# A fused Mamba, FFN and attention block: GpSimd accumulates the states onto the scaled input, and two sum tiles become a fourth state slot and a fourth drive

### What does this kernel compute?

```python
def _selective_scan(u, delta, A, Bm, Cm, D_param):       # part 1: 256 channels, 32 states
    def step(h, inp):
        delta_t, B_t, C_t, u_t = inp
        dA = jnp.exp(delta_t[:, :, None] * A[None])
        dBu = (delta_t * u_t)[:, :, None] * B_t[:, None, :]
        h = dA * h + dBu
        y_t = jnp.einsum('bdn,bn->bd', h, C_t)
        return (h, y_t)
    ...
    return y + u * D_param[None, None, :]                # the skip

# part 3: 512 channels, 16 states
_, h = jax.lax.scan(step, init, (dA_l, dBu_l))
y = jnp.einsum('lbdn,bln->bdl', h, Cm)
y = y + hs * D[None, :, None]                            # the skip
y = y * _silu(gate)

x = _layernorm(x + _L0_attn_ref(...))     # part 1: scan
x = _layernorm(x + _L0_ffn_ref(...))      # part 2: FFN
x = _layernorm(x + _L1_attn_ref(...))     # part 3: Mamba block with a scan
x = _layernorm(x + _L1_ffn_ref(...))      # part 4: attention of 16 heads, then 16 experts
```

### What was edited?

For the chunks whose states GpSimd sums, ScalarE multiplies the input by the skip's weights in its own tile (`base`), and GpSimd adds every state onto that tile, the first included. VectorE's skip is left out there. In chunk 1 of layer 0, VectorE weighs all states, where GpSimd weighed every fourth. The two tiles that held the sums are gone; there are four slots and four drives. The next load of the input's tile waits for the turn to tokens (`tok_mm`) and no longer for the skip. All numbers of `RANKS` and of `EARLIER` are others, so that the order of the instructions changes on every engine.

```diff
-SCAN_BANKS, DRIVES, SLOTS, ROWS, PROBS = 3, 3, 3, 5, 4
+SCAN_BANKS, DRIVES, SLOTS, ROWS, PROBS = 3, 4, 4, 5, 4
...
+POOLED_FROM = 2, 1
+
 def by_tensor(c, layer):
-    return c == 0 or (c, layer) == (1, 0)
+    return c < POOLED_FROM[layer]

 def by_pool(c, layer, k):
-    return by_tensor(c, layer) and k % 4 == 2
+    return c == 0 and k % 4 == 2
...
-    "scans": {"dve": (-1.5, -1.5, -1.5, -1.5, -1.15, -1.35, -1.5, -1.35)},
+    "scans": {"dve": (-0.8, -0.6, -0.7, -1.3, -1.5, -1.5, 0.65, -1.2)},
...
+    "base0": {"act": (1.8, 0.45, 1.6, 0.3)},
+    "base1": {"act": (0.35, -1.35, -1.2, 0.7)},
...
-EARLIER = {'pe': 0.0, 'dve': 0.0, 'act': 0.1, 'pool': 0.4, 'sp': 0.3}
+EARLIER = {'pe': 0.1, 'dve': 0.0, 'act': 0.0, 'pool': 0.3, 'sp': 0.6}
...
-        sum0 = sb("sum0", [P, PAIR, T])
-        sum1 = sb("sum1", [P, PAIR, T])
...
         def sum_of(c, layer, half):
...
-            return (sum1 if layer else sum0)[:, :, 0:SIZES[c]]
+            return (hs[:, PAIR * half:PAIR * (half + 1), 0:SIZES[c]] if layer else x0s[c % 2][:, :, 0:SIZES[c]])
...
             def load_x(self, c):
                 e, x0 = self.e, x0s[c % 2]
-                e.wait_ge(skipped0, c - 2)
+                e.wait_ge(tok_mm, c - 2, 0)
...
+            def base(self, c, layer, half):
+                e, size = self.e, SIZES[c]
+                e.wait_ge(w_ready[layer], c, half)
+                if layer:
+                    e.wait_ge(halved, 0, 0)
+                    e.wait_ge(xdt_mm, c)
+                    e.wait_ge(xbc_mm, c)
+                    tile, weights = hs, half_d1
+                else:
+                    e.wait_ge(a_ready, 0)
+                    e.wait_ge(dbc_mm, c)
+                    tile, weights = x0s[c % 2], d0_plus1
+                for k in range(PAIR * half, PAIR * (half + 1)):
+                    done = self.activation(tile[:, k, 0:size], tile[:, k, 0:size], ACT.Copy, scale=weights[:, k:k + 1])
+                done.then_inc(based[layer].sem, 1)
...
             def gate_y(self, c):
                 e, size = self.e, SIZES[c]
-                e.wait_ge(skipped1, c)
+                if by_tensor(c, 1):
+                    e.wait_ge(skipped1, c)
+                else:
+                    wait_sum(e, c, 1, HALVES1 - 1)
...
             def add_up(self, g, c, layer, k):
                 e, (half, n) = self.e, part_of(layer, k)
-                if by_tensor(c, layer) or n == 0:
+                if by_tensor(c, layer):
                     return
+                if n == 0:
+                    e.wait_ge(based[layer], c - POOLED_FROM[layer], half)
+                else:
+                    e.wait_value(added, plan.add_of[c, layer, k - 1] + 1)
                 wait_weighed(e, g)
                 to = sum_of(c, layer, half)
...
-                self.tt(to, so_far, slot_of(c, layer, k), ALU.add).then_inc(added, 1)
+                self.tt(to, to, slot_of(c, layer, k), ALU.add).then_inc(added, 1)
```

More of the change, by code:

```diff
@@ L182 @@
     keep_busy = load = load_x = dbc = project_dt = softplus_abs = softplus_x = load_log = softplus_log = load_exp = softplus_min = softplus_sum = delta_x = chore = nothing
-    fetch = decay = drive = scan = weigh = carry = add_up = skip0 = skip1 = nothing
+    base = fetch = decay = drive = scan = weigh = carry = add_up = skip0 = skip1 = nothing
     to_tokens = norm_stats = norm_scale = to_channels = ffn_up = ffn_down = hs = nothing
@@ L249 @@
 RANKS = {
[L250 to L256, removed]
@@ L257 @@
-    "decays": {"act": (0.8, 1.65, 1.25, -0.3, 1.6, -0.65, 0.4, -0.4)},
-    "drives": {"pool": (-1.45, 0.95, 0.1, -1.1, -0.4, -1.5, -0.95, -1.5)},
-    "scans": {"dve": (-1.5, -1.5, -1.5, -1.5, -1.15, -1.35, -1.5, -1.35)},
[L260 to L277, removed]
@@ L278 @@
-    "sums": {"pe": (-0.05, 2.2, 2.5, 1.0), "dve": (-0.55, -0.0, -0.15, -0.85), "pool": (-0.7, 1.45, 2.7, 0.1),
-             "sp": (-0.2, 1.25, 0.55, -0.6)},
+    "first": {"pe": (-0.95, 1.95, -1.05, -0.2), "dve": (0.1, 1.3, 0.6, 1.5), "act": (-1.2, -0.35, 0.95, -0.2),
+              "pool": (-0.75, 0.55, -0.85, 0.85), "sp": (-0.4, 0.8, -1.0, 2.7)},
+    "second": {"pe": (2.85, 1.65, 2.95, 1.65), "dve": (2.8, 0.2, 2.6, 2.05), "act": (1.2, 2.7, 2.9, 2.75),
+               "pool": (2.4, 1.8, 2.95, 0.45)},
@@ new lines @@
+    "load_lane": {"sp": (-1.5,)},
+    "chore_lane": {"act": (0.85,)},
+    "fetches": {"sp": (2.4, -0.05, 0.55, 1.4, 2.45, 2.35, 1.2, -0.0)},
+    "decays": {"act": (1.7, 1.55, 0.6, 0.2, 2.1, 1.35, 2.55, 1.05)},
+    "drives": {"pool": (-0.95, -1.45, -1.5, -0.75, -0.65, -0.95, 0.8, 0.7)},
+    "scans": {"dve": (-0.8, -0.6, -0.7, -1.3, -1.5, -1.5, 0.65, -1.2)},
+    "weighs": {"dve": (2.8, 2.4, 1.35, 1.7, -0.8, -1.4, 2.4, -1.35),
+               "pool": (3.0, 2.95, 2.2, 2.4, 0.3, 1.05, 1.55, -0.6)},
@@ new lines @@
+    "carries": {"act": (0.5, 0.55, 0.7, 1.4, -0.95, 1.85, 0.25, -1.05)},
+    "adds": {"pe": (-1.1, -0.65, 0.5, -1.5, -0.15, -0.9, -0.45, 0.35),
+             "pool": (0.25, 1.0, 0.3, -1.25, -1.35, -1.35, -1.35, -0.8)},
+    "skips": {"dve": (2.45, 0.55, 0.0, 1.4, 2.45, -0.1, 2.45, 2.25)},
+    "base0": {"act": (1.8, 0.45, 1.6, 0.3)},
+    "base1": {"act": (0.35, -1.35, -1.2, 0.7)},
+    "into_heads": {"pe": (0.35, 0.35, 1.0, 0.6), "dve": (-0.45, 1.8, 0.15, 0.9), "act": (-0.35, 0.25, 1.25, 2.9),
+                   "pool": (-1.0, 0.0, 0.3, 1.75), "sp": (-0.55, 1.6, -0.1, 2.2)},
@@ new lines @@
+    "projections": {"pe": (0.75, 2.65, -1.15, -1.15), "act": (0.4, 2.65, 2.3, -0.7)},
+    "scores": {"pe": (0.85, 2.25, 1.25, 0.0), "dve": (1.55, 1.85, 0.65, -0.05), "act": (-0.3, 0.75, -0.75, 0.55)},
+    "products": {"pe": (-1.3, 1.55, 1.0, 0.5), "dve": (0.2, 2.85, 0.25, 1.75), "act": (0.0, 2.9, 2.7, 3.0)},
+    "results": {"pe": (2.5, 2.75, 1.0, -1.0), "dve": (1.9, 2.35, 1.7, -0.3), "act": (2.8, 2.8, 2.85, 2.8)},
+    "experts": {"sp": (1.5, 1.75, 1.8, 2.5)},
+    "routing": {"pe": (2.2, 1.8, 3.0, -0.45), "dve": (2.35, 2.5, 1.75, 1.8), "act": (-0.4, 3.0, 2.35, -0.7),
+                "pool": (0.1, 2.65, 1.3, 1.3)},
@@ L280 @@
+    "weights": {"sp": (0.55, 1.3, 0.4, 1.85)},
+    "hidden": {"pe": (2.4, 1.7, 2.25, -1.5), "dve": (2.95, 1.7, 3.0, -1.15), "act": (2.1, 2.05, 2.95, -0.2)},
+    "weighed": {"dve": (0.35, 0.75, -1.5, -1.5), "pool": (-0.85, 1.75, -1.5, 0.2)},
+    "sums": {"pe": (0.35, 2.15, 0.6, 2.45), "dve": (1.35, 2.1, 1.35, 2.35), "pool": (0.15, 1.3, -0.45, 0.45),
+             "sp": (-0.2, 0.0, -0.05, 0.05)},
 }
@@ L403, in slot_free @@
     def slot_free(self, g):
[L405 to L408, removed]
+        return (("add", g - SLOTS),) if g >= SLOTS else ()
     def scans(self):
@@ L455, in adds @@
                 yield Stage(run, (pe(size, size),), (("weigh", g),), (("add", g),))
[L456 to L462, removed]
+            else:
+                after = (("weigh", g),) + ((("based", c, layer, half),) if n == 0 else ())
+                gives = (("add", g),) + ((("y", c, layer + half),) if n == STATES[layer] - 1 else ())
+                yield Stage(run, (pool(PAIR * size),), after, gives)
     def skips(self):
@@ L470, in skips @@
             half, n = divmod(k, STATES[layer])
-            if n == STATES[layer] - 1:
+            if by_tensor(c, layer) and n == STATES[layer] - 1:
                 run = partial(self.p.skip1, c, half) if layer else partial(self.p.skip0, c)
@@ L474, in skips, with bases, base0, base1 @@
                 yield Stage(run, (dve(width, width),), (("add", g),), (("y", c, layer + half),))
+def bases(p, layer):
+    for c in range(POOLED_FROM[layer], CHUNKS):
+        for half in range(HALVES1 if layer else 1):
+            read = (("rows1", c), ("ts", c)) if layer else (("dbc", c),)
+            yield Stage(partial(p.base, c, layer, half), (act(SIZES[c] + 90, SIZES[c] + 90),),
+                        (("w", c, layer + half), *read), (("based", c, layer, half),))
+def base0(p):
+    yield from bases(p, 0)
+def base1(p):
+    yield from bases(p, 1)
 class Chain:
@@ L509, in first @@
             if c:
-                yield Stage(partial(p.load_x, c), (dma(size),), (("y", c - 2, 0),) if c > 1 else (), (("x0", c),),
+                yield Stage(partial(p.load_x, c), (dma(size),), (("tok", c - 2, 0),) if c > 1 else (), (("x0", c),),
                             lag=2.4)
@@ L831, in weave @@
     units = Units(p, reached)
-    lanes = [*Chain(p).lanes(), Lane("load_lane", load_lane(p)), Lane("chore_lane", chore_lane(p)), *units.lanes(), *Attention(p).lanes()]
+    lanes = [*Chain(p).lanes(), Lane("load_lane", load_lane(p)), Lane("chore_lane", chore_lane(p)), *units.lanes(),
+             Lane("base0", base0(p), 2), Lane("base1", base1(p), 2), *Attention(p).lanes()]
     def places(stage):
@@ L920, in __init__ @@
         self.carry_of = self.numbered(lambda c, layer, k: c < LAST)
-        self.add_of = self.numbered(lambda c, layer, k: not by_tensor(c, layer) and k % STATES[layer])
+        self.add_of = self.numbered(lambda c, layer, k: not by_tensor(c, layer))
```

(13 more changed lines are left out.)

### What did one profiled run look like?

One profiled execution on the slowest core, in us unless ns is written; L12 is line 12 of the kernel. 1 busy time (PEld: TensorE's weight loads), 2 busy tenths in 40 slices (PEclk: granted clock), 3 DMA queues, 4 the chain that ended last, 5 costly groups with the idle time before them and its releaser, 6 DMA issues. The chain is left out here.

```text
span 1262.8 us, 18483 instructions
## 1 busy us (share of the span) xinstructions
PE 1167.3 (92%) x5996; PEld 954.9 (76%) x5996; DVE 924.6 (73%) x1674; ACT 653.5 (52%) x1715; POOL 603.6 (48%) x497
## 2 busy tenths in 40 slices
PE   6779777897998889999999999999999999999897
PEld 5667566776887777777777887888878877777686
DVE  5998899998999998899995499963353344444433
ACT  7754965568785344777862564644531133333200
POOL 3784578886888797688960188820000000000000
PEclk9999999998998899999999999999999999999999
DMA  4665244441666575367762466633336633221363
GB/s 138 213 208 175 75 136 143 134 130 66 186 206 192 158 218 168 103 202 213 227 204 60 158 209 215 206 124 113 130 109 172 202 110 113 96 93 63 104 193 105
DMA packets 105440, 191.64 MB, mean 152 GB/s; under 512 B 11648, under 2 KB 42368, under 8 KB 105088
## 3 DMA queue, kind: packets, MB, share of 16 engines
q1 hardware_dynamic: 91520, 177.42, 45.0%
q10 hardware_dynamic: 13824, 13.05, 3.1%
HBM read 176.33 MB, written 14.09 MB: 151 GB/s over the span
## 5 line engine op out<-in xcount | busy, mean ns | idle before, releaser
L2122 DVE TENSOR_TENSOR_SCAN scan_banks<-scan_banks,h_end,drive 128x256 f32<-128x256 f32 x464 | 325.9, 741 | 8.9 <-ACT scan_banks L1830 3.7
L2499 POOL TENSOR_TENSOR stats_b<-stats_b,neg_half 128x2 f32<-128x2 f32 x12 | 8.6, 717 | 411.2 <-DVE stats_b L2295 246.9
L2450 POOL TENSOR_TENSOR drive<-w0T,bc_rows 128x512 f32<-128x512 f32 x128 | 162.7, 1282 | 71.1 <-DVE scan_banks L2122 26.1
L2496 POOL TENSOR_TENSOR sum<-sum,state 128x512 f32<-128x512 f32 x144 | 183.7, 1275 | 24.6 <-DVE state L2134 22.0
L2450 POOL TENSOR_TENSOR drive<-w1T,bc_rows 128x512 f32<-128x512 f32 x128 | 162.9, 1280 | 47.2 <-DVE scan_banks L2122 28.2
L2134 DVE TENSOR_TENSOR state<-scan_banks,bc_rows 128x512 f32<-128x512 f32 x232 | 156.8, 676 | 0.7
L1531 PE MATMUL score_banks<-state,ident 128*128 128x256 f32 x384 | 99.9, 397 | 40.9 <-POOL state L2476 20.7
L1501 PE MATMUL work_bank<-hT,streamed_w 128*128 128x256 f32 x504 | 121.1, 382 | 0.2 <-ACT kv L1999 0.2
L1830 ACT ACTIVATE scan_banks<-delta1T,a 128x256 f32<-128x256 f32 x256 | 111.8, 472 | 13.5 <-DVE state L2134 11.4
L1830 ACT ACTIVATE scan_banks<-delta0T,a 128x256 f32<-128x256 f32 x256 | 110.8, 468 | 13.2 <-DVE state L2134 8.8
L1531 PEld LDWEIGHTS score_banks<-state,ident 128*128 128x128 f32 x384 | 68.1, 190 | 61.7 <-DVE state L2134 28.3
(11 more groups left out here) (221 smaller groups left out, 2356.9 us busy)
## 6 DMA issues: line engine op xcount, KB each, us to landing
bc_rows<-bc_rows SPq DMA_DIRECT2D x256, 256.0 KB, 3.7
streamed_w<-in_w_head SPq DMA_DIRECT2D x64, 384.0 KB, 4.7
expert_w<-in_w_moe SPq DMA_DIRECT2D x52, 384.0 KB, 4.5
kv_past<-kv ACTq DMA_DIRECT2D x48, 256.0 KB, 4.0
kv<-in_w_moe SPq DMA_DIRECT2D x32, 384.0 KB, 4.3
kv<-kv_past SPq DMA_DIRECT2D x16, 768.0 KB, 4.7
kv<-kv_past SPq DMA_DIRECT2D x16, 512.0 KB, 4.0
streamed_w<-in_w_moe SPq DMA_DIRECT2D x16, 384.0 KB, 5.1
```

What stands on the lines that cost most here:

```text
L2122: done = e.engine.tensor_tensor_scan(states, decays, drive[g % len(drive)][:, i, 0:size], h_end[layer][:, n, kt:kt + 1], ALU.mult, ALU.add)
L2450: self.tt(drive[g % len(drive)][:, :, 0:size], w_of(layer, c)[:, PAIR * half:PAIR * (half + 1), 0:size], rows_of(g, c, 0), ALU.mult).then_ ...
L2496: self.tt(to, so_far, slot_of(c, layer, k), ALU.add).then_inc(added, 1)
```

### How fast was the old version?

| | |
|---|---|
| median of 3 runs | 1263.74 us (1263.59 to 1272.73) |
| profiled execution, its own time | 1264.1 us |
| span of the profile | 1262.8 us |
| PE busy | 1167.3 us (92%), 5996 matmuls |
| DVE busy | 924.6 us (73%) |
| ACT busy | 653.5 us (52%) |
| POOL busy | 603.6 us (48%) |

### Did it help?

New time over old: 0.9952, so close to no change.

| | before | after |
|---|---|---|
| median of ten runs | 1265.43 us | 1259.53 us (1256.9 to 1262.24) |
| ratio | 1 | 0.9952, 95% interval 0.9935 to 0.9969 |
| span of the profile | 1262.8 us | 1257.7 us |
| DVE busy | 924.6 us | 917.4 us |
| POOL busy | 603.6 us | 605.6 us |

What follows compares the result with a forecast made beforehand. The prediction took VectorE to bound the kernel up to about 631 us, with TensorE full from 568 us on. From 1263.7 us it took 7.2 for VectorE's lighter work and 2 for the fourth drive: about 1255 us, range 1238 to 1272 us.

Steps and rivals of the forecast that it cites:

- VectorE sets the pace up to 631 us: Up to about 631 us VectorE was taken as the limit, busy 61.95 and 63 of 63 us in two stretches.
- Net 7.2 us off VectorE: On VectorE, sixteen pooled skips (12.6 us) go and eight weighings in chunk 1 of layer 0 (5.4 us) come.
- All of the 7.2 us count: The sum to the end time subtracted VectorE's whole net 7.2 us, though a few skips lie behind 631 us.
- the prediction's own rule: The end moves by what the change does to VectorE ahead of 631 us, and no more.
- Skips behind 631 us cost nothing: Behind 631 us, with TensorE full from 568 us, VectorE's skips were claimed to cost 0 us.
- 2 us for the fourth drive: On GpSimd, a fourth drive lets it run further ahead of scans it awaited 43.7 us; put at 2 us.
- The new order is the main doubt: The changed instruction order on all engines had no profile row of its own and got no size.
- The other side, 1277 us: GpSimd and VectorE both full: about ten VectorE waits of 1.27 us, ending near 1277 us; slower by over 1%: 0.13.
- the three cases: Whole kernel: faster by over 1% (chance 0.37), within 1% (0.50), slower by over 1% (0.13).

### Why the prediction came close, and which terms were off

The main cause, shown by a run that took it away and one that put it back: the skips of the pooled chunks no longer stand on VectorE. These are the sixteen instructions by which VectorE added the input times the skip's weights to the sums that GpSimd had made, in the chunks whose states GpSimd sums. VectorE was busy for 235.3 of 253 us from 252 to 505 us and for 121.1 of 126 us from there to 631 us, and TensorE is full behind it. With these skips replaced in the old kernel by reductions of 0.15 us, in the old order and with three drives and slots, it took 0.9953 of its time; the whole change takes 0.9952. TensorE was then 26 matmuls, 4 to 5 us, further on at 631 us and kept the lead. With sixteen like instructions put back on VectorE, the new kernel took 1270.4 us, and the gain was gone. That the two ratios agree so well is probably in part chance: the whole change also gives VectorE eight weighings (products of the states with C), which by their run cost some 3 us, though not clear of noise; what they cost, the rest of the change, order or buffers, must have brought.

Point by point:

- *VectorE sets the pace up to 631 us.* Held in the main. The two stretches that were read (61.95 and 63 of 63 us) are the fullest; in the seven others from 63 us on VectorE was busy for 90 to 97% of the time. With the skips replaced in the old kernel, 9.8 us less on VectorE brought 0.47% (6.0 us); with sixteen like instructions in the new one, 15.0 us more cost 10.9 us; with the new weighings cut to two columns, 5.6 us less brought some 3 us. By these medians each us of VectorE was worth 0.5 to 0.75 us, and in the first two runs more if only what lies ahead of 631 us is counted: 6.0 us for about 7, and 10.9 us for 11.4. With the skips cut to two columns in the old kernel the time did not move (ratio 0.9990 to 1.0014), but ahead of 631 us that run took only 0.9 us off VectorE.
- *Net 7.2 us off VectorE: 12.6 for sixteen skips, less 5.4 for eight weighings.* Held in size: its busy time fell by 7.2 us (924.6 to 917.4). The price came near because it was the skips' own medians in the trace, 857 and 581 ns, which include their wait beside GpSimd; all sixteen together were busy for 13.4 us. From the skips that read their sum from PSUM (468 and 472 ns for the same 256 columns) it would have come out at 7.5 us, and little would have been left after the weighings.
- *All of the 7.2 us count, though a few of the skips lie behind 631 us, where they cost nothing.* This is the weakest step of the sum. Not a few but eight of the sixteen lay there, 5.5 us of the 13.4; the eight ahead of 631 us took 7.9 us. By the prediction's own rule that leaves 7.9 less 5.4, or 2.5 us. TensorE indeed had only 2.0 us less work left at 631 us. The other 3 us of the difference between the two spans came behind 631 us, where it was idle for 14.8 in place of 16.8 us and ran 1.1 us less of fillers (matmuls whose results nobody reads). Which part of the change did this, the eight later skips, the order or the buffers, is not shown.
- *Skips behind 631 us cost nothing.* Open. With the skips gone from the old kernel, the lead at 631 us, 4 to 5 us, is most of the gain of 6.0 us. But with sixteen like instructions added to the new one, six of them behind 631 us, TensorE also lost 4.0 us of busy time between 631 and 884 us.
- *2 us for the fourth drive (one more tile for the inputs of the scans that GpSimd makes).* Not shown. GpSimd's wait for scans fell from 43.7 to 10.8 us as its mechanism said, but its wait for the rows' transfer rose from 41.0 to 63.7 us, and VectorE's own wait for drives up to 660 us was 2.2 us before and after. With three drives in the new order the kernel takes 1.3% more, so that order needs the fourth; what it would bring to the old order is open.
- *The new order is the main doubt.* Rightly so, and the doubt was larger than the range: the new work in the old priorities took 1287.0 us (ratio 1.0170), the old work in the new ones 1324.9 us (1.0466), both outside 1238 to 1272 us. As far as these two runs show, the range held because the new priorities came together with the work that they suit.
- *The other side, 1277 us, by VectorE waiting for drives and slots.* It did not come: VectorE's waits for drives stayed at 2.2 us. With three drives in the new order the time was 1276.7 us, but there GpSimd waited for scans, 91.9 us.

The sum was 9.2 us, to 1255 us, and 1259.5 us were measured, inside the range and within 1%, the likeliest of the three cases. The direction and its cause were right. That the size came this near is in part luck: the sum counted 7.2 us where its own rule gives 2.5, and 2 us for a drive for which VectorE did not wait any less. How the remaining difference splits between order and buffers is not settled, since neither can be taken away without the other.

### What carries over to other kernels?

Price an instruction by its durations where it stands in the trace, beside what runs there, and not by its columns: here cutting a skip from 256 columns to 2 took its median only from 857 to 640 ns, since the short one mostly waits. Then count the instructions on each side of the point where another engine becomes the full one: here only eight of sixteen lay ahead of it, and a saving of 3.6 us, of which 0.9 us lay ahead, paid nothing that could be measured. Of a saving of 9.8 us, some 7 us of it ahead, 6.0 us were paid. When the order is made by a scheduler with tuned priorities, the priorities and the work belong together: test a change with priorities made for it, and don't read a cross of the two as the worth of either part.

### What did the runs show of the hardware?

A VectorE instruction that takes two operands from SBUF waited for GpSimd's running instruction: with 2 columns it took 205 to 1309 ns, and two of them that began inside a pair of GpSimd instructions ended with the pair. A reduction over 2 columns of the same sum, in the same places, took 133 to 156 ns, and weighings, with one operand in PSUM, stayed at 658 to 693 ns before and after. The Trainium skill, "SBUF — State Buffer", section "Who interferes with whom", says that a VectorE instruction with two SBUF inputs contends with a GpSimd instruction that reads SBUF, that the ports they share are an exclusive lock, and that reductions on trn2 never contend. These traces agree: the longest 2-column skip, 1309 ns, is about one GpSimd instruction of 1267 ns.
